# Second pass of a four-layer kernel: row splits before the transpose, and DMA transposes in place of TensorE's

**Trace summary.** How to read it: one execution, slowest core, us unless ns; L and a number is a source line. 1 busy time by engine, 2 the same in 40 slices (tenths; PEclk the granted TensorE clock), 3 DMA queues, 4 the chain that set the end, 5 groups by cost and what they waited for, 6 DMA issues and landing times. The chain is left out here.

```text
span 3064.8 us, 45759 instructions
## 1 busy us (share of the span) xinstructions
PE 2877.8 (94%) x17600; PEld 1676.2 (55%) x17600; DVE 1586.2 (52%) x3444; ACT 972.4 (32%) x1541; POOL 159.2 (5%) x619
## 2 busy tenths in 40 slices
PE   3889899998989999899869999999999999999999
PEld 2666566566666566566434544545445445445444
DVE  5787878788787878878563222222222222222221
ACT  4554536365464545534351001011011010110110
POOL 0000000000000000000000000000000000000000
PEclk7999999999999999999979999999999999999999
DMA  7224234152422425124161111011011011011010
GB/s 277 75 97 173 83 112 171 70 206 76 164 112 87 170 96 206 49 97 165 55 213 56 42 42 55 28 56 56 28 56 56 28 56 56 28 56 49 35 42 28
DMA packets 58782, 276.35 MB, mean 90 GB/s; under 512 B 4611, under 2 KB 4611, under 8 KB 33539
## 3 DMA queue, kind: packets, MB, share of 16 engines
q1 hardware_dynamic: 58566, 273.33, 24.0%
HBM read 206.20 MB, written 67.11 MB: 89 GB/s over the span
## 5 line engine op out<-in xcount | busy, mean ns | idle before, releaser
L185 PE MATMUL bw_bank<-wt,lnT 128*128 128x512 f16 x4608 | 1013.1, 380 | 1.7 <-DVE wt L172 1.6
L185 PEld LDWEIGHTS bw_bank<-wt,lnT 128*128 128x128 f16 x4608 | 451.2, 98 | 536.7 <-DVE wt L172 3.7
L1246 DVE SCALAR_TENSOR_TENSOR xt<-bw_bank,unscale,xt 128x512 f32<-128x512 f32 x128 | 93.2, 749 | 895.1 <-PE bw_bank L1359 895.1
L185 PE MATMUL w_bank<-ctxN,probT 128*128 128x512 f16 x1536 | 339.0, 381 | 3.3 <-DVE xt L652 1.9
L185 PE MATMUL bw_bank<-w,lnT 128*128 128x512 f16 x1536 | 337.3, 379 | 0.0
L1229 ACT ACTIVATE lnT<-bt_bank 128x512 f16<-128x512 f32 x128 | 66.5, 603 | 662.5 <-PE bt_bank L1388 662.5
L185 PEld LDWEIGHTS w_bank<-ctxN,probT 128*128 128x128 f16 x1536 | 149.5, 98 | 200.0 <-DVE xt L652 15.6
L185 PEld LDWEIGHTS bw_bank<-w,lnT 128*128 128x128 f16 x1536 | 148.3, 98 | 174.1 <-issue 0.8
L185 PE MATMUL t_bank<-ctxT,ln3T 128*128 128x512 f16 x768 | 170.7, 379 | 4.7 <-DVE expT L642 2.8
L185 PE MATMUL t_bank<-w,ln3T 128*128 128x512 f16 x768 | 171.0, 379 | 4.0 <-DVE expT L642 4.0
L652 DVE TENSOR_TENSOR xt<-w_bank,xt 128x512 f32<-128x512 f32 x256 | 158.9, 682 | 2.7 <-PE w_bank L912 2.4
(11 more groups left out here) (160 smaller groups left out, 3373.4 us busy)
## 6 DMA issues: line engine op xcount, KB each, us to landing
xt<-x SPq DMA_DIRECT2D x64, 1024.0 KB, 7.0
crow<-c_rows SPq DMA_DIRECT2D x32, 1024.0 KB, 5.0
ctxN<-c_rows SPq DMA_DIRECT2D x32, 1024.0 KB, 5.3
x<-xt SPq DMA_DIRECT2D x32, 1024.0 KB, 4.6
out<-xt SPq DMA_DIRECT2D x32, 1024.0 KB, 5.5
w<-c_cols SPq DMA_DIRECT2D x16, 1024.0 KB, 9.0
ctxT<-c_cols SPq DMA_DIRECT2D x16, 1024.0 KB, 8.7
ln2T<-w SPq DMA_DIRECT2D x32, 512.0 KB, 6.0
```

Of the source, the lines that this page charges most:

```text
L185: last = nc.tensor.matmul(dst, left(hl, c), right(hr, c), start=(c == 0 and n == 0), stop=(stop and c == blocks - 1 and n == 2))
L1246: nc.vector.scalar_tensor_tensor(part, wbank.bank("main", slot, k)[:], unscale[:, 0:1], part, ALU.mult, ALU.add).then_inc(wbank.sem("main" ...
```

**Old kernel.**

| what | before |
|---|---|
| median of 3 runs | 3065.78 us (3065.12 to 3067.76) |
| span of the profiled execution | 3064.8 us |
| PE busy | 2877.8 us (94%) |
| DVE busy | 1586.2 us (52%) |
| ACT busy | 972.4 us (32%) |
| DMA, mean | 90 GB/s |

**Reference program.**

```python
x = x + _L0_xattn_ref(_layernorm(x), ctx_4096, ctx_4096)
x = x + _L0_ffn_ref(_layernorm(x), ...)
x = x + _L1_xattn_ref(_layernorm(x), ctx_4096)
# the second pass of the kernel:
x = x + _L1_ffn_ref(_layernorm(x), W, b, A, B, gate_w, gate_b)

def _L1_ffn_ref(h, W, b, A, B, gate_w, gate_b):       # RANKS = (8, 16, 32, 64)
    out = einsum('bsd,od->bso', h, W) + b             # 2048 x 2048
    probs = softmax(h @ gate_w.T + gate_b)            # 4 choices of rank
    weight, selected = top_k(probs, 1)
    weight = weight / sum(weight)
    lora = stack([h @ A[:r].T @ B[:, :r].T for r in RANKS])
    return out + weight * lora[selected]
```

**Modification.** ACT now makes `ln` twice from the same rows: in float32, and as f16 (`ln_high`). DVE subtracts one from the other into `ln_low` (f16). SP then transposes each 128 x 2048 f16 half into `lnT` with one DMA. The TensorE transposes of `ln`, the ACT and DVE evictions of their banks and their waits go. In slot 0, DVE makes `ln_low` after the split of the last weights. SP's loop over slots is written out, and the scratch for dynamic DMAs is set to 2048 bytes.

```diff
@@ -1042,6 +1042,8 @@
         return shared.w0.half if q == 0 else lambda h, c: wt.half(h, (q - 1) * DC + c)
 
     ln = sb("ln", [P, D])
+    ln_high = sb("ln_high", [P, D], F16)
+    ln_low = sb("ln_low", [P, D], F16)
     lnT = sb("lnT", [P, 2, 2, DC, P], F16)
     ag_sb = sb("ag_sb", [P, 2, DC, AG], F16)
 
@@ -1073,11 +1075,13 @@
     def counted(name, stages):
         return Counted(sem(name), stages, tiles, per_round, first)
 
-    T_STAGES = [("hmT", 1, 0), ("lnT", 4, 1)]
+    T_STAGES = [("hmT", 1, 0)]
     W_STAGES = [("down", 1, 0), ("main", 4, 0)]
     tbank = Banks(nc, ctx, "bt", counted("bt_filled", T_STAGES))
     wbank = Banks(nc, ctx, "bw", counted("bw_filled", W_STAGES))
-    high_ready = counted("high_ready", [("hmT", 1, 0), ("lnT", 4, 1)])
+    high_ready = counted("high_ready", [("hmT", 1, 0)])
+    lnh_ready = counted("lnh_ready", [("ln", 1, 1)])
+    lnl_ready = counted("lnl_ready", [("ln", 1, 1)])
     steps = counted("bsteps", [("gate", 12, 0), ("ln", NQ, 1)])
     stats_ready = counted("bstats_ready", [("ln", 1, 1)])
     pool_steps = counted("bpool_steps", [("ln", 3, 1)])
@@ -1093,6 +1097,7 @@
     up_high = sem("up_high")
     up_low = sem("up_low")
     gb_loaded = sem("gb_loaded")
+    ln_turned = [sem(f"ln_turned{k}") for k in range(2)]
     ag_high = sem("ag_high")
     ag_low = sem("ag_low")
     high_split = sem("high_split")
@@ -1103,6 +1108,10 @@
 
     def tile(slot, offset):
         return slot.n + offset + per_round * slot.rounds
+
+    def turned(slot, offset):
+
+        return 32 * ((slot.n + offset) // 2 + 2 * slot.rounds + 1)
 
     def schedule(eng, stages):
 
@@ -1145,12 +1154,29 @@
 
                         sp.wait_ge(x_stored[j], 16 * ((slot.n + 2) // 4 + slot.rounds))
                     sp.dma_start(xt[:, j, :], x3[bass.ds(tile(slot, 2) * P, P), :]).then_inc(x_loaded[j], 16)
+                if here(slot, 1):
+                    par = (slot.n + 1) % 2
+                    if here(slot, -1):
+
+                        wbank.wait_filled(sp, "main", slot.back(1), NQ - 1)
+                    if slot.n == 0 and not slot.rounds:
+                        sp.wait_ge(up_low, 2)
+                    sp.wait_ge(lnh_ready.sem, lnh_ready.after("ln", slot))
+                    sp.dma_start_transpose(lnT[:, par, 0], ln_high[:]).then_inc(ln_turned[par], 16)
+                    sp.wait_ge(lnl_ready.sem, lnl_ready.after("ln", slot))
+                    sp.dma_start_transpose(lnT[:, par, 1], ln_low[:]).then_inc(ln_turned[par], 16)
                 if here(slot, 0):
                     wbank.wait_read(sp, "main", slot, NQ - 1)
                     sp.dma_start(out[bass.ds(tile(slot, 0) * P, P), :], xt[:, slot.n % 4, :]
                                  ).then_inc(x_stored[slot.n % 4], 16)
 
-            schedule(sp, stages)
+            for s in range(first, 4):
+                stages(Slot(s))
+            for r in range(tiles // 4 - 2):
+                for s in range(4, 8):
+                    stages(Slot(s, r))
+            for s in range(tiles - 4, tiles):
+                stages(Slot(s))
             for j in range(4):
                 sp.wait_ge(x_stored[j], 16 * (tiles // 4))
 
@@ -1207,28 +1233,25 @@
                         nc.scalar.activation(up2[row:row + 1, :], stage_bias[row:row + 1, :], ACT.Copy,
                                              scale=shared.bias_scale[row:row + 1, :]).then_inc(up_high, 1)
                 if here(slot, 1):
+                    act.wait_ge(rstd_ready.sem, rstd_ready.after("ln", slot))
                     if slot.n >= 0:
 
-                        tbank.wait_filled(act, "lnT", slot.back(1), 3)
-                    act.wait_ge(rstd_ready.sem, rstd_ready.after("ln", slot))
+                        act.wait_ge(lnl_ready.sem, lnl_ready.after("ln", slot.back(1)))
                     nc.scalar.activation(ln[:], xt[:, (slot.n + 1) % 4, :], ACT.Identity, scale=rstd[:], bias=shift[:]
                                          ).then_inc(ln_ready.sem, 1)
+                    if slot.n >= 0:
+
+                        act.wait_ge(ln_turned[slot.n % 2], turned(slot, 0))
+                    nc.scalar.activation(ln_high[:], xt[:, (slot.n + 1) % 4, :], ACT.Identity, scale=rstd[:],
+                                         bias=shift[:]).then_inc(lnh_ready.sem, 1)
                 if here(slot, 0):
                     tbank.wait_filled(act, "hmT", slot)
                     b = tbank.bank("hmT", slot)
                     nc.scalar.activation(hmT1[:], b[:, 0:P], ACT.Copy)
                     nc.scalar.activation(hmT2[0:MAXR, :], b[0:MAXR, 0:P], ACT.Copy).then_inc(high_ready.sem, 1)
-                if here(slot, 1):
-                    if once:
-                        split_w(2)
-                        split_w(3)
-                        act.wait_ge(up_low, 2)
-                    for k in range(4):
-                        tbank.wait_filled(act, "lnT", slot, k)
-                        b = tbank.bank("lnT", slot, k)
-                        nc.scalar.activation(
-                            lnT[:, (slot.n + 1) % 2, 0, 4 * k:4 * k + 4, :].rearrange("p a b -> p (a b)"), b[:], ACT.Copy
-                        ).then_inc(high_ready.sem, 1)
+                if once:
+                    split_w(2)
+                    split_w(3)
 
             schedule(act, stages)
 
@@ -1238,6 +1261,12 @@
 
                 for c in range((q - 1) * DC, q * DC):
                     split_low(nc, dve, wt, c, scale[:, 0:1], high_split, low_split, 0)
+
+            def ln_split(slot):
+
+                dve.wait_ge(ln_ready.sem, ln_ready.after("ln", slot))
+                dve.wait_ge(lnh_ready.sem, lnh_ready.after("ln", slot))
+                nc.vector.tensor_tensor(ln_low[:], ln[:], ln_high[:], ALU.subtract).then_inc(lnl_ready.sem, 1)
 
             def main(slot, k):
 
@@ -1294,6 +1323,8 @@
                     dve.wait_ge(steps.sem, base + NQ)
                     nc.vector.memset(fence[:], 0.0)
                     nc.vector.bn_aggr(mv[:], st6[:]).then_inc(stats_ready.sem, 1)
+                    if not once:
+                        ln_split(slot)
                 if slot.n == -1:
 
                     nc.vector.memset(up2[MAXR:P, :], 0.0).then_inc(up_blank, 1)
@@ -1327,14 +1358,8 @@
                     main(slot, 1)
                     if once:
                         split_w(3)
+                        ln_split(slot)
                     main(slot, 2)
-                if here(slot, 1):
-                    for k in range(4):
-                        dve.wait_ge(high_ready.sem, high_ready.after("lnT", slot, k + 1))
-                        two = [lnT[:, (slot.n + 1) % 2, h, 4 * k:4 * k + 4, :].rearrange("p a b -> p (a b)")
-                               for h in range(2)]
-                        nc.vector.tensor_tensor(two[1], tbank.bank("lnT", slot, k)[:], two[0], ALU.subtract
-                                                ).then_inc(tbank.sem("lnT", slot, k), 1)
                 if here(slot, 0):
                     main(slot, 3)
 
@@ -1361,7 +1386,7 @@
 
             def stages(slot):
                 if here(slot, 0):
-                    tbank.wait_read(pe, "lnT", slot.back(1), 3)
+                    pe.wait_ge(ln_turned[slot.n % 2], turned(slot, 0))
                     if slot.n == 0 and not slot.rounds:
                         pe.wait_ge(ag_low, 1)
                     b = wbank.take(pe, "down", slot)
@@ -1379,14 +1404,6 @@
                     lora_up(b0, 0)
                     lora_up(b1, 1)
                     lora_up(main(slot, 2), 2)
-                if here(slot, 1):
-                    pe.wait_ge(ln_ready.sem, ln_ready.after("ln", slot))
-                    for k in range(4):
-                        b = tbank.take(pe, "lnT", slot, k)
-                        for m in range(4):
-                            c = 4 * k + m
-                            last = nc.tensor.transpose(b[:, m * P:(m + 1) * P], ln[:, c * P:(c + 1) * P], ident[:])
-                        last.then_inc(tbank.filled.sem, 1)
                 if here(slot, 0):
                     lora_up(main(slot, 3), 3)
 
@@ -1431,7 +1448,7 @@
         "b_up": np.ascontiguousarray(np.asarray(L1_ffn_B).T),
         "bias": np.ascontiguousarray(np.asarray(L1_ffn_b).reshape(1, D)),
     }
-    nc = bacc.Bacc("TRN2", target_bir_lowering=False, num_devices=1)
+    nc = bacc.Bacc("TRN2", target_bir_lowering=False, num_devices=1, dynamic_dma_scratch_size=2048)
     aps = {n: nc.dram_tensor(n, a.shape, F32, kind="ExternalInput").ap() for n, a in arrays.items()}
     out = nc.dram_tensor("out", (rows, D), F32, kind="ExternalOutput").ap()
     program(nc, **aps, out=out)
```

**Forecast.** The prediction took TensorE to set the pace in the second pass. From 3065.8 us it took 59 saved, added 22 for start-up and 8 for tile 1's low half: 3037 us, range 3010 to 3200.

**Effect.** The kernel needs nearly the same time, 0.35% less.

| | before | after |
|---|---|---|
| median of 5 runs | 3065.78 us (3064.52 to 3068.75) | 3056.86 us (3051.69 to 3058.14) |
| span of the profiled execution | 3064.8 us | 3053.5 us |
| PE busy | 2877.8 us | 2820.7 us |

The changed kernel is faster: the ratio is 0.9965, with a 95% interval of 0.9954 to 0.9976. That is 9 us, where 29 were forecast.

A forecast was written before the change was run, and what follows sets the result against it.

The forecast's parts named there:

- Step 1: Second pass: TensorE sets the pace, a narrow product every 46.53 us; the change takes 16 float32 transposes from each tile.
- Step 2: Second pass: with the transposes, the fourth product's weight loads start 1.85 us later; over 32 tiles, 59 us saved.
- Step 3: Second pass, off the path: ACT pass 2.1 us, DVE subtraction 2.5, two DMA transposes some 5 each, about 30 available.
- The feared case: Two DMA transposes at 25 us each end some 19 us late every tile: about 3645 us.
- Step 4: Start of second pass: tile 0's transposes stand behind weight loads in SyncE's order, so tile 0 is ready 22 us later.
- Step 5: Slot 0: tile 1's low half forms after the last weight split, then must be transposed: about 8 us more.

**Why the prediction had the direction and missed the size.**

**The main cause.** The change saves TensorE 1.75 us in each tile, 52.5 us over 30 tiles, and gives most of it back in three places: 27.2 us at the start of the second pass, 11.7 in longer periods, 5.4 in the slot of tile 0 (the stretch in which TensorE multiplies tile 0 and the other engines prepare tile 1). In the two profiled executions the first pass, which the change does not touch, was 3.2 us shorter after it; with that the sum is the 11.3 us between their spans. The largest is the start of the second pass: the first narrow product begins 46.3 us after the first weight load, not 19.1. SyncE, which issues the DMAs, issues twelve weight loads before it comes to tile 0's transposes, though the halves are ready 13 us or more earlier, and the first transpose then stays 10.2 us in the queue. With tile 0's transposes issued after the fourth load, and so ahead of the last eight, the kernel took 3035.5 us instead of 3056.9. In the longer periods it is a stall of 1.6 to 1.9 us behind each jump back to the head of TensorE's four-tile loop. With the loop moved by 128 instructions and nothing else, the stall was gone and the kernel took 3048.3 us.

**Step 1, TensorE sets the pace and the transposes are on its path: right.** The undisturbed period fell from 46.53 to 44.78 us.

**Step 2, the saving is 59 us (32 tiles at 1.85 us each): wrong, and this is the step that failed.** The stretch from tile 1 to tile 31 shrank by 40.8 us, 18 less, and the whole forecast was 20 us too low. The start was put 5 us too cheap and the slot of tile 0 nearly 3 us too dear, which offset each other in part. Three errors are in the 59 us.
- The price of one tile's transposes was read between starts of weight loads (1.85 us). Between matmuls, which set the pace, it is 1.75 (1.96 to 0.21). Over 30 tiles that is 3 us.
- It was counted for 32 tiles. Tile 0's transposes lie in the start-up, and tile 1's lay in a slot where TensorE waits for split weights anyway. Two times 1.85 us is 3.7 us too much.
- The other 11.7 us have no term in the forecast: the 30 periods are 12.4 us above 30 times 44.78, where before they were 0.8 above 30 times 46.53. The periods behind the five jumps back hold 9.6 of the 12.4. The period behind the wait for tile 1 holds 1.6: TensorE had idled 3.3 us, and from 1647.5 to 1661.0 its granted clock was 0.87, a mixture of its levels of 1.2 and 2.4 GHz, while it was 1.00 in the window ahead. With the low half of tile 1 formed earlier that wait was gone, and this period was 44.78.

**Step 3, the added work is hidden: right for tiles 2 to 31.** ACT's second pass took 2.08 us, DVE's subtraction 2.29, and a transposed half landed 4.4 us after its issue, where some 5 us were forecast. The pair had about 30 us. The feared case, a transpose of 25 us, did not come. The Trainium skill ("Advanced Engine Details and Errata", section on the X-Bar transpose) says that on this chip transposing DMAs are as fast as regular ones. In the rate the trace does not agree: while two transposed halves moved (2524 to 2528), the DMA view shows a mean of 212 GB/s, and 387 while plain weight loads moved (1557 to 1568), with the DMA engines busy throughout in both. From issue to landing it does not show: a transposed half of 512 KB took 4.4 us, plain transfers of 512 KB a median of 5.8 us in the busier first pass, and those of 1024 KB from 4.2 to 10.8 us by kind.

**Step 4, the start gives back 22 us because the transposes stand behind the weight loads: right in mechanism, 5 us short.** It was 27.2. The forecast gave the two transposes 5 us each behind the last load. From the end of the loads to the narrow product it took 14.8 us, as the first transpose alone held SyncE's queue for 10.2. With the order put right, 4.4 us of loss stayed. By the timelines they are the price of the chain itself, which no run took apart: two passes of ACT, the subtraction, and a transpose that must land whole, where the old way passed quarters from engine to engine.

**Step 5, the low half of tile 1 comes 8 us late: right in kind, but the wait was 3.3 us.** The slot of tile 0 grew by 5.4. Beside the 3.3 us, TensorE waited 7.1 us for `hmT` (the low-rank part, transposed) where it had waited 5.2, and 3.6 us in all for split weights where it had waited 1.6; the removed transposes took 1.8 us off. Why `hmT` comes later is not shown. Moving the subtraction ahead of the weight splits took the 3.3 us away but made the third wide product wait 1.9 us longer for its weights, and the median did not move (3056.2).

**What to carry to other kernels.**

- When work moves from an engine to a DMA, read what stands ahead of it in the issuing engine's program at the first tile. The steady state hid 4.4 us a transpose easily; the start lost 27, and one move in the order gave back 21.
- A small shift of a loop within its instructions can be worth as much as a change: 8.5 us here, where the whole change gained 9. When a loop's head shows a stall with no releaser, put idle instructions ahead of the loop and see whether the stall goes, before any theory of contention.
- Price what is taken from a pipelined engine by the distance between its matmuls on both sides, and multiply only by the tiles in which that engine sets the pace.

**What the runs showed of the hardware.**

**TensorE stalls for instructions after a jump back, depending on where the loop lies.** Instructions arrive as packets of 16 KB in a DMA queue of their own (152 packets, 2.49 MB in the kernel after). The kernel after, DMA view of 2143.0 to 2145.2 in 40 slices, around a loop head at 2144.27 (the queue's numbers are packets, MB and share of 16 engines):

```profile
DMA  0000000000000000000000000000000900000000
...
q8 instruction: 1, 0.02, 3.2%
```

One packet starts near 2144.7, some 0.45 us after the head, and by its share (3.2% of 16 engines over 2.2 us) takes 1.1 us. The narrow product's pairs of weight load and matmul run off at some 35 ns each, so the 66 instructions of 33 pairs are gone after 1.2 us. The next matmul starts only 3.06 us after the head. In the wide product a pair takes 0.22 us. With 128 idle instructions ahead of TensorE's loop in the changed kernel, the stall was gone (3056.9 to 3048.3 us). With 88 ahead of it in the kernel before, which has no transposing DMA, the stall appeared, again after 33 matmuls (3064.9 to 3077.1 us). Both shifts were worked out on the assumption that a packet holds 256 instructions, and both came out as it says. That the place of the loop makes the stall is shown by these two runs; that the wait is for the packet is inferred from its time, as the profile does not name the engine that a packet is for. The kernel before has such a packet too, some 0.4 us after its loop head at 2502.72, and no wait. The Trainium skill ("Runtime: NRT & Kernel Launch", section on instruction fetch mechanics) says that a taken branch to a place outside the two pages held forces a fetch of the target page before execution can go on, and that fetching is otherwise hidden by the rate of issue. The trace agrees that only heads reached by a jump stall, and not in where: at the head TensorE waited at most 0.3 us, and the 1.6 to 1.9 us came 33 matmuls behind it.

**A transposing DMA occupies the DMA engines with small packets.** The hardware queue went from 58,566 packets to 191,686, with 137,731 under 512 bytes in the kernel after against 4,611 before, and its share of 16 engines' span from 24.0% to 30.3%. TensorE's undisturbed period did not show it. The kernel after, DMA view, first 2524 to 2528 (transposes only), then 1557 to 1568 (plain weight loads only):

```profile
DMA packets 3337, 0.85 MB, mean 212 GB/s; under 512 B 3337, under 2 KB 3337, under 8 KB 3337
...
q1 hardware_dynamic: 3337, 0.85, 115.2%
```

```profile
DMA packets 2142, 4.26 MB, mean 387 GB/s; under 512 B 64, under 2 KB 64, under 8 KB 2142
...
q1 hardware_dynamic: 2142, 4.26, 104.5%
```
